# The last 512 down-projection columns of a transformer layer, one token tile at a time

### What does this kernel compute?

```python
x = layernorm(x + attention(x, Wqkv, Wproj, bproj))
# feed-forward, I = 5632, H = 2048
gate, up = split(x @ w_gu.T)          # w_gu, w_down from 4-bit codes and scales
h = silu(gate) * up
y = h @ w_down.T
y = y / sqrt(mean(y * y, axis=-1) + 1e-6)
x = layernorm(x + y)                  # the output, float32
```

### Which lines change?

- The last quarter (`oc == 3`) of the last chunk is computed by `pe_down_last`: token tile outside, weight tile inside. So each weight tile is used four times at distances of 44 matmuls. The ring holds nine of the quarter's eleven; the other two are loaded once, earlier, into the new `wdx`, in the place of an idle transposed-activation buffer.
- VectorE finishes each tile of the last chunk completely (`dve_finish_last`) before it takes the next, where before it took the first steps for all four tiles and then overlapped the rest of neighbouring tiles. GpSimd's order follows.
- The residual of the last tile gets a fourth buffer, in the place of a gate/up weight buffer, and is loaded near the end of the last chunk's gate/up operations.
- The last tile's norm is written in two halves of 1024 columns; SyncE issues the store of the first, GpSimd of the second.

```diff
+def pe_down_last(t, S, M):
+    first = (4 * FCH - 1) * DN_UT
+    t.wait_ge(S.y_evac, 16 * (FCH - 1) + 8)
+    for tt in range(4):
+        for ut in range(DN_UT):
+            du = first + ut
+            if tt == 0 and ut < WD_RING:
+                t.wait_ge(S.wd_in[du % WD_RING], 16 * (du // WD_RING + 1))
+            elif tt == 0:
+                t.wait_ge(S.wdx_in[ut - WD_RING], 16)
+            w = M.wd[du % WD_RING] if ut < WD_RING else M.wdx[ut - WD_RING]
+            for j in range(4):
+                mm = t.matmul(M.bank(4 + tt), M.hffnT[:, 4 * ut + j, tt * 128:(tt + 1) * 128],
+                              w[:, j, :], start=(ut == 0 and j == 0),
+                              stop=(ut == DN_UT - 1 and j == 3))
+        mm.then_inc(S.down_done, 1)
...
-        for oc in range(4):
+        for oc in range(4 if ch + 1 < FCH else 3):
             pe_down(t, S, M, ch, oc)
+    pe_down_last(t, S, M)
...
+def dve_finish_last(v, S, M):
+    for tt in range(4):
+        r = 4 * (FCH - 1) + tt
+        buf = M.res[res_slot(r)]
+        v.wait_ge(S.y_evac, 16 * FCH - 4 + tt + 1)
+        v.bn_stats(out=M.statY[tt][:, 3, :],
+                   in_=M.y[tt][:, 1536:2048]).then_inc(S.y_stat, 1)
...
+        v.bn_aggr(out=M.aggY[tt][:],
...
+        v.wait_ge(S.y_rms, r + 1)
+        v.wait_ge(S.res_in[res_slot(r)], 16 if r == TILES - 1 else 16 * (r // 3 + 1))
+        v.scalar_tensor_tensor(out=buf[:], in0=M.y[tt][:], scalar=M.rmsY[tt][:], in1=buf[:],
+                               op0=ALU.mult, op1=ALU.add).then_inc(S.f_part, 1)
+        v.wait_ge(S.f_part, 2 * r + 1)
+        for oc in range(4):
+            bn = v.bn_stats(out=M.statY[tt][:, oc, :], in_=buf[:, oc * 512:(oc + 1) * 512])
+        bn.then_inc(S.f_part, 1)
+        v.wait_ge(S.f_part, 2 * r + 2)
+        v.bn_aggr(out=M.aggF[tt][:],
+                  in_=M.statY[tt][:].rearrange("p a b -> p (a b)")).then_inc(S.f_var, 1)
+        v.wait_ge(S.f_rstd, r + 1)
+        for half in range(2):
+            cols = slice(1024 * half, 1024 * (half + 1))
+            out = v.tensor_scalar(out=buf[:, cols], in0=buf[:, cols],
+                                  scalar1=M.aggF[tt][:, 0:1], scalar2=M.rstdF[tt][:],
+                                  op0=ALU.subtract, op1=ALU.mult)
+            if half == 1 or r == TILES - 1:
+                out.then_inc(S.out_done, 1)
...
 def pool_res_load(g, S, M, r):
-    if r >= 3:
+    if r == TILES - 1:
+        g.wait_ge(S.up_done, FCH * GU_OPS - 3)
+    elif r >= 3:
         g.wait_ge(S.out_stored[r % 3], 16 * (r // 3))
...
+    pool_res_load(g, S, M, TILES - 1)
+    for r in range(TILES - 4, TILES - 1):
+        pool_rms(g, S, M, r)
+        pool_rstd_f(g, S, M, r)
+        pool_out_store(g, S, M, r)
+    r = TILES - 1
+    pool_rms(g, S, M, r)
+    pool_rstd_f(g, S, M, r)
+    g.wait_ge(S.out_done, TILES + 1)
+    g.dma_start(out=M.d_out[r * 128:(r + 1) * 128, 1024:2048],
+                in_=M.res[3][:, 1024:2048]).then_inc(S.out_stored[3], 16)
...
+            if op == 34 and ch == FCH - 1:
+                y.wait_ge(S.up_done, (FCH - 1) * GU_OPS)
+                for j in range(2):
+                    y.dma_start(out=M.wdx[j][:],
+                                in_=M.d_wdn[3, WD_RING + j]).then_inc(S.wdx_in[j], 16)
...
+    r = TILES - 1
+    y.wait_ge(S.out_done, TILES)
+    y.dma_start(out=M.d_out[r * 128:(r + 1) * 128, 0:1024],
+                in_=M.res[3][:, 0:1024]).then_inc(S.out_half, 16)
+    y.wait_ge(S.out_half, 16)
```

More of the change, by code:

```diff
@@ L75, in weights_stored, with res_slot @@
     return 16 * sum(1 if v < GU_OPS else 2 for v in range(u % 2, u + 1, 2))
+def res_slot(r):
+    return 3 if r == TILES - 1 else r % 3
 def down_base(ch, oc):
@@ L143, in __init__ @@
         self.y_rms = a("y_rms")
-        self.res_in = many("res_in", 3)
+        self.wdx_in = two("wdx_in")
+        self.res_in = many("res_in", 4)
         self.f_part = a("f_part")
@@ L149, in __init__ @@
         self.out_done = a("out_done")
-        self.out_stored = many("out_stored", 3)
+        self.out_stored = many("out_stored", 4)
+        self.out_half = a("out_half")
 class Mem:
@@ L226, in __init__ @@
                     at(r3 + 32768, "res1", [128, H], F32),
-                    at(r4 + 16384, "res2", [128, H], F32)]
+                    at(r4 + 16384, "res2", [128, H], F32),
+                    at(r3, "res3", [128, H], F32)]
+        self.wdx = [at(r4 + 24576 + 4096 * j, f"wdx{j}", [128, 4, 512], BF16) for j in range(2)]
         self.P = [at(r5 + 2048 * j, f"P{j}", [128, 1024], BF16) for j in range(3)]
@@ L525, in act_y_evac @@
     for tt in range(4):
-        a.wait_ge(S.down_done, down_base(ch, oc) + DN_UT + tt)
+        last = ch == FCH - 1 and oc == 3
+        a.wait_ge(S.down_done, down_base(ch, oc) + (1 if last else DN_UT) + tt)
         if oc == 0 and ch >= 1:
@@ L687, in dve_finish @@
             yield
+def dve_finish_last(v, S, M):
[5 more added lines that the diff above has]
+                   in_=M.y[tt][:, 1536:2048]).then_inc(S.y_stat, 1)
+        v.wait_ge(S.y_stat, FCH + tt)
+        v.wait_ge(S.out_done, r - 3)
+        v.bn_aggr(out=M.aggY[tt][:],
+                  in_=M.statY[tt][:].rearrange("p a b -> p (a b)")).then_inc(S.y_ms, 1)
+        v.wait_ge(S.y_ms, 3 * r + 1)
+        v.tensor_tensor(out=M.msY[tt][:, 0:1], in0=M.aggY[tt][:, 0:1], in1=M.aggY[tt][:, 0:1],
+                        op=ALU.mult).then_inc(S.y_ms, 1)
+        v.wait_ge(S.y_ms, 3 * r + 2)
+        v.tensor_tensor(out=M.msY[tt][:, 1:2], in0=M.msY[tt][:, 0:1], in1=M.aggY[tt][:, 1:2],
+                        op=ALU.add).then_inc(S.y_ms, 1)
+        v.wait_ge(S.y_rms, r + 1)
[17 more added lines that the diff above has]
+                out.then_inc(S.out_done, 1)
 def dve_program(v, S, M):
@@ L707, in dve_program @@
             next(finish, None)
-        for oc in range(4):
+        for oc in range(4 if ch + 1 < FCH else 3):
             dve_y_stats(v, S, M, ch, oc)
-        finish = dve_finish(v, S, M, ch)
-    for _ in finish:
-        pass
+        if ch + 1 < FCH:
+            finish = dve_finish(v, S, M, ch)
+    dve_finish_last(v, S, M)
 def pool_x(g, S, M, gc, q):
@@ L771, in pool_res_load @@
 def pool_res_load(g, S, M, r):
-    if r >= 3:
+    if r == TILES - 1:
+        g.wait_ge(S.up_done, FCH * GU_OPS - 3)
+    elif r >= 3:
         g.wait_ge(S.out_stored[r % 3], 16 * (r // 3))
-    g.dma_start(out=M.res[r % 3][:],
-                in_=M.d_h1[r * 128:(r + 1) * 128, :]).then_inc(S.res_in[r % 3], 16)
+    g.dma_start(out=M.res[res_slot(r)][:],
+                in_=M.d_h1[r * 128:(r + 1) * 128, :]).then_inc(S.res_in[res_slot(r)], 16)
 def pool_out_store(g, S, M, r):
@@ L781, in pool_out_store @@
                 in_=M.res[r % 3][:]).then_inc(S.out_stored[r % 3], 16)
-    if r + 3 < TILES:
+    if r + 3 < TILES - 1:
         pool_res_load(g, S, M, r + 3)
@@ L820, in pool_program @@
         pool_res_load(g, S, M, r)
-    for ch in range(FCH):
+    for ch in range(FCH - 1):
         for tt in range(4):
@@ L828, in pool_program @@
                 pool_out_store(g, S, M, 4 * ch + tt - 1)
-    for r in range(TILES - 3, TILES):
+    pool_res_load(g, S, M, TILES - 1)
[9 more added lines that the diff above has]
+                in_=M.res[3][:, 1024:2048]).then_inc(S.out_stored[3], 16)
+    for r in range(TILES - 4, TILES - 1):
         g.wait_ge(S.out_stored[r % 3], 16 * (r // 3 + 1))
+    g.wait_ge(S.out_stored[3], 16)
 def sp_codes(y, S, M, u):
@@ L961, in sp_program @@
                     sp_wd_load(y, S, M, du)
+            if op == 34 and ch == FCH - 1:
[3 more added lines that the diff above has]
+                                in_=M.d_wdn[3, WD_RING + j]).then_inc(S.wdx_in[j], 16)
         for k in range(4 * DN_UT):
             du = ch * 4 * DN_UT + k + WD_RING
-            if du < FCH * 4 * DN_UT:
+            if du < FCH * 4 * DN_UT - 2:
                 sp_wd_load(y, S, M, du)
+    r = TILES - 1
[3 more added lines that the diff above has]
+    y.wait_ge(S.out_half, 16)
 def build_nc():
```

### What does the profiler show before the change?

How to read it: one execution, slowest core, us unless ns; L and a number is a source line. 1 busy time by engine, 2 the same in 40 slices (tenths; PEclk the granted TensorE clock), 3 DMA queues, 4 the chain that set the end, 5 groups by cost and what they waited for, 6 DMA issues and landing times.

```text
span 4270.0 us, 67177 instructions; the slowest of 8 cores (4261.4 to 4270.0 us)
## 1 busy us (share of the span) xinstructions
PE 4096.9 (96%) x26992; PEld 2317.2 (54%) x27392; DVE 925.9 (22%) x1351; ACT 1441.3 (34%) x1666; POOL 285.7 (7%) x419
## 2 busy tenths in 40 slices
PE   5899999999999999999799999999999999999995
PEld 2466667666666666666455444444444444444442
DVE  5112222232222322222034201012100300031103
ACT  0155555555555555556833200000000000000000
POOL 1100000000000000000023100000000000000001
PEclk9999999999999999999999999999999999999997
DMA  9945546455554645556356545447444644455332
GB/s 192 196 100 123 128 108 143 107 115 134 114 123 109 137 115 128 120 121 119 79 194 227 184 176 194 159 146 256 149 158 153 229 170 158 153 183 197 138 130 93
DMA packets 196189, 635.67 MB, mean 149 GB/s; under 512 B 49200, under 2 KB 79920, under 8 KB 158768
## 3 DMA queue, kind: packets, MB, share of 16 engines
q1 hardware_dynamic: 144576, 447.79, 30.6%
q0 software_dynamic: 51312, 183.55, 22.3%
HBM read 660.67 MB, written 119.54 MB: 183 GB/s over the span
## 4 chain that ended last, share of the span: by engine, by line
PE 93%; DMA 3%; ACT 1%; issue 1%; DVE 1%; POOL 0%; another core or an unknown queue 0%; ACTq 0%; DVEq 0%; POOLq 0%
PE pJ L289 15%; PE pC L320 11%; PE pJ L275 10%; PE pS L304 9%; PE pS L392 7%; PE pS L396 7%; PE pS L415 7%; PE pS L353 5%; PE pJ L396 4%; PE pC L392 4%; PE pC L396 4%; PE pJ L392 4%; PE pC L415 4%; PE pJ L415 4%; DMA x<-xc 2%; ACT P L487 1%
## 5 line engine op out<-in xcount | busy, mean ns | idle before, releaser
L487 ACT ACTIVATE P<-pS 128x1024 bf16<-128x1024 f32 x1024 | 1041.3, 1023 | 740.6 <-PE pS L304 727.9
L289 PE MATMUL pJ<-x,wq 128*128 128x512 bf16 x2983 | 764.0, 384 | 74.9 <-DMA ident_bf<-ident 40.0
L320 PE MATMUL pC<-V,P 128*128 128x129 bf16 x8192 | 633.7, 220 | 30.5 <-ACT P L487 23.4
L320 PEld LDWEIGHTS pC<-V,P 128*128 128x128 bf16 x8192 | 542.0, 97 | 214.2 <-issue 84.5
L304 PE MATMUL pS<-Q,K 128*128 128x512 bf16 x1827 | 561.4, 379 | 10.9
L289 PEld LDWEIGHTS pJ<-x,wq 128*128 128x128 bf16 x3072 | 302.2, 99 | 434.2 <-issue 89.8
L275 PE MATMUL pJ<-wq,x 128*128 128x256 bf16 x4096 | 514.8, 273 | 0.4
L275 PEld LDWEIGHTS pJ<-wq,x 128*128 128x128 bf16 x4096 | 400.8, 98 | 134.8
L595 DVE RECIPROCAL rcp<-pC 128x4 f32<-128x4 f32 x64 | 11.7, 183 | 1517.0 <-PE pC L320 1517.0
L392 PE MATMUL pS<-h1T,wgu 128*128 128x512 bf16 x1408 | 318.3, 379 | 0.1
L396 PE MATMUL pS<-h1T,wgu 128*128 128x512 bf16 x1408 | 318.3, 379 | 0.0
(11 more groups left out here) (69 smaller groups left out, 2750.9 us busy)
## 6 DMA issues: line engine op xcount, KB each, us to landing
wgu<-wgu_scr SPq DMA_DIRECT2D x176, 1024.0 KB, 5.8
x<-xc POOLq DMA_DIRECT2D x256, 512.0 KB, 11.1
wd<-wdn_scr SPq DMA_DIRECT2D x176, 512.0 KB, 3.3
wgu_scr<-bits SPq DMA_DIRECT2D x44, 1024.0 KB, 8.5
wdn_scr<-bits SPq DMA_DIRECT2D x44, 512.0 KB, 4.7
xr<-xrows SPq DMA_DIRECT2D x16, 1024.0 KB, 6.2
h_scr<-h1f SPq DMA_DIRECT2D x16, 1024.0 KB, 4.7
res<-h_scr POOLq DMA_DIRECT2D x16, 1024.0 KB, 7.8
```

Source lines behind the costliest of these rows:

```text
L289: mm = t.matmul(out, M.wq[:, pair, part, hc, h * 128:(h + 1) * 128], x[:, hc, :], start=(hc == 0), stop=(hc == HC - 1))
L320: mm = t.matmul(M.pC[:, o:o + 129], M.P[n % 3][:, h * 512 + qt * 128:h * 512 + (qt + 1) * 128], M.V[s % 2][:, 2 * p + h, l, :], start=(p = ...
L487: a.activation(out=M.P[n % 3][:], in_=M.pS[n % 2][:], func=AF.Exp, bias=0.0, scale=NORM).then_inc(S.exp_done, 1)
```

### What were the times without the change?

| | us |
|---|---|
| median of 3 runs | 4273.65 |
| lowest run | 4271.99 |
| profiled execution, its own time | 4271.61 |
| its span on the slowest core (core 2) | 4270.0 |
| spans of the eight cores | 4261.4 to 4270.0 |
| TensorE busy on core 2 | 4096.9 (96%) |

### What was expected?

VectorE was taken to set the end: 4192.5 plus four tiles of 11.0 us gives 4236.5; the 11.2 us behind it, less up to 1 us, puts the span's end at about 4247. Predicted time 4250.5 us, range 4243 to 4258.

### Did it help?

New time over old: 0.9941, so faster.

The changed kernel takes 0.9941 of the time before, 95% interval 0.9923 to 0.9958. Its undisturbed runs took 4246.24, 4246.88 and 4248.34 us beside 4270.59 to 4273.82 us before. Predicted were 4250.5 us in a range of 4243 to 4258, so the prediction holds. (The plain median of its six runs, 4368.16 us, isn't used: in three of them the cores of one die, in one of these of both, ran at a lower clock, which also happens to the kernel before.)

What follows compares the result with a forecast made beforehand.

Steps and rivals of the forecast that it cites:

- TensorE loses nothing to the order: Last 512 columns: TensorE keeps its 38.0 us, a token tile completing every 9.5 us, with the weight ring and early extras sufficing.
- VectorE takes 11.0 us a tile and sets the end: Finish of the last chunk: VectorE needs 11.0 us a tile against TensorE's 9.5, so it ends at 4236.5 instead of 4258.8.
- The last store's halves save up to 1 us of the 11.2 us behind VectorE: End of the span: storing the last output in halves on two queues saves up to 1 us of 11.2.
- The residual wait of 7.16 us goes: Last tile's finish: the 7.16 us wait for its residual, loadable only after an earlier store freed its buffer, disappears.
- The way to a slower kernel: Last quarter: TensorE waits for weights and GpSimd's store issues delay each tile, losing all 23 us and more: 4278 us.

### Why was the prediction right?

The main cause of the measured gain is the order in which TensorE computes the last 512 columns, one token tile at a time. It makes the first tile complete 28.5 us before TensorE ends, and the norms, which had all stood behind TensorE, start there. With that order alone put back (weight tile outside, all else as changed) the time from the start of ScalarE's last copy, which marks TensorE's end, to the end of the span went from 24.9 to 50.8 us, against 49.6 us before the change, and the ratio to before was 0.9997. The gain needs the new finish too, since the old one first waits for all four tiles; TensorE's new order with the old finish was not run. In steps: the fourth buffer alone took off 7.4 us (49.6 to 42.2), the new finish with the half stores and early weight tiles put 8.6 us on (42.2 to 50.8), and TensorE's order took off 25.9 us (50.8 to 24.9).

- **TensorE loses nothing to the order.** Said: 9.5 us a tile and no wait for weights. The tiles came 9.50 us apart. The first came 9.49 us after the third quarter's last copy. So nothing was lost to weight loads, which the prediction had named as the first step to a slower kernel.
- **VectorE takes 11.0 us a tile and sets the end.** Measured 11.1 us a tile, and VectorE waited for TensorE at the first tile only; it came to the last tile 4.9 us after this was ready. It finished at 4238.6 where 4236.5 was said: 1.5 us because TensorE was that much later in this execution (the last copy of `y` starts at 4221.9 after 4220.4; near 3022 us, long ahead of the changed stage, the same ScalarE instruction was already 1.5 us later), the rest from 0.1 us more a tile. The 11.0 us were added up from 2.9 us from a tile's last statistics to its rms factor and 8.75 us from the residual add to the output, less about 0.6 us of a slowed GpSimd operation. The 2.9 us start at the fourth tile's statistics and end at the first tile's factor, two different tiles; but in the old order the first tile's small operations stood right behind the fourth tile's statistics, so the same instructions lie between. One tile took 2.88 us in the changed kernel (4194.06 to 4196.94), and from residual add to output 8.13 us (4230.44 to 4238.57).
- **The last store's halves save up to 1 us of the 11.2 us behind VectorE.** This term was sized too small: 8.2 us were left, 3.0 less. With the last tile stored whole it was 9.4 us, so the halves give 1.2 us. The other 1.8 us belong to the tile by tile finish: with the old finish it was 11.0 us also with the fourth buffer added, with the new finish 8.2 us also with TensorE's old order. Before, the outputs of the last two tiles were ready within 2.3 us of each other, so two stores of 1 MB moved at the very end, and GpSimd took 1.61 us over the issue of the first while VectorE was at the norm (timeline of the kernel before):

```profile
4255.30 1.28 DVE L684 TENSOR_SCALAR res<-res,aggF,rstdF 128x2048 f32<-128x2048 f32 x1
4257.49 1.35 DVE L684 TENSOR_SCALAR res<-res,aggF,rstdF 128x2048 f32<-128x2048 f32 x1 [0.91 <-POOL rstdF L767]
...
4257.35 1.61 POOL L780 DMA_DIRECT2D out<-res  x1
4259.40 0.53 POOL L780 DMA_DIRECT2D out<-res  x1 [0.44 <-issue]
```

  In the changed kernel the last two tiles are 11.1 us apart, and the second last is stored before. The last issue began 0.56 us after VectorE's end before (4259.40) as it did with the last tile stored whole (4238.41), so the slow issue can have cost time only by starting the first store's data later. How the 1.8 us split between that and the crowded data was not tried. The errors of this term (2 us too little saved) and of the one above (2 us too early) nearly cancelled in the span: 4247 was said, 4246.8 came. That closeness is luck; the range would have held either error alone.
- **The residual wait of 7.16 us goes.** It did, but the prediction gave the fourth buffer no price of its own in the new order. Alone in the kernel before, the buffer takes off 7.4 us. In token-tile order with three buffers the last residual is in time, and the kernel still loses 4.1 us: GpSimd waits 4.16 us for the first tile's store before it can issue the load, and the second tile's rms factor stands behind that wait.
- **The way to a slower kernel** had GpSimd delaying each tile by its stores. In the changed kernel an issue took 0.63 us and each small operation 0.2 to 0.6 us; GpSimd was ready again 0.65 us before VectorE had the next tile's mean square. With three buffers a delay of this kind came on one tile, from the wait for a store and not from its issue.

What the change gives up: the old finish, which worked on neighbouring tiles in turn, took 6.4 us from one residual add to the next, the new one 11.1 us. VectorE now stands 1.4 us and 1.3 us a tile waiting for GpSimd, the norm in two halves takes 1.53 us where it took 1.28, and about 1.7 us are first steps that the old finish had done before the adds. Behind TensorE, with four tiles to go, the new finish costs 11.4 us, of which 9.9 us are longer waits for GpSimd (10.8 against 0.9 us) and 1.0 us is the norm in halves (from the last copy's start to VectorE's end 42.6 us with the tile by tile finish and the weight tile outside, 31.2 us with the old finish and the fourth buffer alone). Below TensorE's work most of it is hidden. Token-tile order with neighbouring tiles overlapped was not tried.

### What carries over to other kernels?

When a long serial finish stands behind the last matmuls, look at the order in which these complete their outputs: a loop that finishes everything at once leaves the finishing engine idle for the whole stage (34.7 us here), and turning the loops cost nothing here, where the weights of the stage all stayed on the chip and the matmuls kept their pace. Then compare the finish of one tile with the matmuls of one tile (11.1 to 9.5 us here), since the longer sets the end, and change the finish together with the loops: the new finish without the new loops was slower. And read what stands behind a wait in an engine's program: in the new order the extra buffer paid because GpSimd no longer waited for a store with another tile's factor behind that wait, not because the data came sooner.

### What did the runs show of the hardware?

How long GpSimd's small operations took depended on what VectorE did beside them. In the kernel before (timelines of GpSimd and VectorE):

```profile
4224.13 0.21 POOL L751 TENSOR_SCALAR epsY<-msY 128x1 f32<-128x1 f32 x1 [0.16 <-DVE msY L660]
...
4225.21 2.07 POOL L751 TENSOR_SCALAR epsY<-msY 128x1 f32<-128x1 f32 x1 [0.16 <-POOL rmsY L754]
4227.43 0.57 POOL L754 TENSOR_TENSOR rmsY<-epsY,powB 128x1 f32<-128x1 f32 x1
...
4255.68 0.98 POOL L764 TENSOR_SCALAR epsF<-aggF 128x1 f32<-128x1 f32 x1 [9.60 <-DVE aggF L678]
...
4224.85 2.35 DVE L668 SCALAR_TENSOR_TENSOR res<-y,rmsY,res 128x2048 f32<-128x2048 f32 x1
4227.30 2.47 DVE L674 BATCH_NORM_STATS2 statY<-res 128x6 f32<-128x512 f32 x4
```

The same operation on 128 values took 0.21 us beside VectorE's small operations and 2.07 us when it started inside VectorE's residual add, and it ended 0.08 us after the add did (4227.28 and 4227.20). Beside the statistics from 4227.30 on the following one took its usual 0.57 us. Another such operation that started inside the last norm but one (4255.30 to 4256.58) took 0.98 us in place of 0.21 us and ended at 4256.66, again 0.08 us after it. The issue of the store that began at 4257.35 likewise lasted until the norm beside it had ended (4258.96 and 4258.84); with the fourth buffer alone added it did so again (1.60 us from 4250.32, the norm to 4251.80).

The Trainium skill, "SBUF — State Buffer", section "Who interferes with whom", says that a VectorE instruction with two SBUF inputs contends with a GpSimd one that reads SBUF, that one with a single input outside the two-port modes doesn't, and that one in such a mode, if it was issued first, blocks GpSimd until it ends. The rows on the residual add (two inputs; 2.07 us) and the statistics (one; 0.57 us) agree. The norm has a single input, and the 0.98 us beside it fit the last of the three; its mode itself no run here shows.

In the tile by tile finish these operations fall into gaps in which VectorE waits for them, and none was slowed: all took 0.21 to 0.22 us or 0.56 to 0.57 us.
